# Sliding-window attention by row tiles, with the mask added on the vector engine

### What does this kernel compute?

```python
def _L0_attn_ref(x, w_qkv, w_out):           # x: (4, 256, 256) f32
    B, S, E = x.shape
    H, D = (NUM_HEADS, HEAD_DIM)             # 16 heads of 16, window 64
    qkv = x @ w_qkv.T
    qkv = qkv.reshape(B, S, 3, H, D).transpose(2, 0, 3, 1, 4)
    q, k, v = (qkv[0], qkv[1], qkv[2])
    o = _sliding_window_attention(q, k, v)   # softmax over keys 0 to 64 behind the query
    o = o.transpose(0, 2, 1, 3).reshape(B, S, E)
    return o @ w_out.T
# x = layernorm(x + _L0_attn_ref(x, w_qkv, w_out)); then cross attention, ...
```

### Which lines change?

Two fills become one group of eight heads (four groups a batch). The queries' and keys' 128 partitions are taken as four tiles of 32 rows, each holding two heads; the keys are stored twice (`kx`), once with the even heads' rows and once with the odd heads', the rest zero. A product of 32 rows gives both heads' scores, 256 columns, and each row tile writes its own PSUM bank. VectorE reads the four banks, adds the mask and writes to SBUF; maximum and exponential then work from SBUF. The values stay padded, but with the even head in columns 0 to 15 and the odd one in columns 16 to 31, so that two heads accumulate into one 32-row output tile and the output projection contracts over 256 instead of 512. GpSimd puts together the values of the shifted window instead of a third projection. The first loads are cut into queries', keys' and values' weights with their own semaphores, only the identity, masks and parities of the constants come early, and the layer norm's second half moves into the first group of the next batch.

```diff
-FILLS = 8
 D0P = 32
+QUADS = P // D0P
+GROUPS = KT * TPB
+H0F = H0 // KT
...
         qT = U3.cut(2, KT, S)
-        kmask = U3.cut(2, KT, 8, S)
-        sm = U3.cut(4, 4, P)
-        PT = U3.cut(4, 4, P)
+        kx = U3.cut(2, 2, 2, KT * 2 * WIN)
+        sm = U3.cut(4, H0F, P)
+        PT = U3.cut(2, H0F, P)
+        vpad = U3.cut(2, 3, H0 * D0P)
+        w_o0 = U3.cut(KT, E)
+        oT = U3.cut(KT, S)
...
+        mx = sb("mx", [P, 4, H0F])
+        rsum = sb("rsum", [P, 4, H0F])
+        rinv = sb("rinv", [P, 4, H0F])
...
+        def on_act(n):
+            return n % GROUPS in (1, 2)
+        def pt_done(n):
+            count = sum(on_act(i) == on_act(n) for i in range(n + 1))
+            return G["a_pt_act" if on_act(n) else "a_pt_dve"], count
...
             load(xT[:, :, 0:S], d["xT"][:, :, 0:S], "ld_x")
-            load(w_qkv[:, :, :], d["w_qkv"], "ld_attn0")
-            load(cst[:, :], d["cst"], "ld_const")
+            for n, part in enumerate(("ld_q0", "ld_k0", "ld_v0")):
+                load(w_qkv[:, :, n * E:(n + 1) * E], d["w_qkv"][:, :, n * E:(n + 1) * E], part)
+                if n == 1:
+                    load(cst[:, 0:C_BLK], d["cst"][:, 0:C_BLK], "ld_k0")
             load(xT[:, :, S:B * S], d["xT"][:, :, S:B * S], "ld_rest")
-            load(w_o0, d["w_o0"], "ld_wo0")
-            load(x_row[:, :, :], d["x"].rearrange("(t p) e -> p t e", p=P), "ld_xrow")
+            load(w_o0, d["w_o0"], "ld_rest")
+            load(x_row[:, :, :], d["x"].rearrange("(t p) e -> p t e", p=P), "ld_rows")
...
-            for n in range(FILLS * B + 8):
-                b, i = divmod(n, FILLS)
-                if n < FILLS * B:
+            def a_mixed_values(b):
+                pool.wait_ge(G["a_v_sb"], b + 1)
+                real = lambda w, lo, hi: vpad[lo:hi, b % 2, w, :].rearrange("p (h c d) -> p h c d", c=4, d=D0)[:, :, 0:4:3, :]
+                pool.wait_ge(G["a_norm"], GROUPS * b + 1)
+                for j, (w, lo, hi) in enumerate(((1, 0, WIN), (0, WIN, P))):
+                    g.tensor_copy(real(2, lo, hi), real(w, lo, hi)).then_inc(G["a_vmix"], 1)
+                    pool.wait_ge(G["a_vmix"], 2 * b + j + 1)
+            for n in range(NG + 1):
+                b, i = divmod(n, GROUPS)
+                if i == 1 and b < B:
+                    a_mixed_values(b)
+                if i == 0 and b > 1:
+                    for t in range(TPB):
+                        rstd_of(2 * (b - 2) + t)
+                if n < NG:
                     pool.wait_ge(G["a_rinv"], n + 1)
                     g.tensor_tensor(sm[:, n % 4, :, :], sm[:, n % 4, :, :],
-                                    rinv[:, n % 8, :].unsqueeze(2).broadcast_to([P, 4, P]), ALU.mult).then_inc(G["a_norm"], 1)
-                if i == 5 and b > 0:
-                    for t in range(TPB):
-                        rstd_of(2 * (b - 1) + t)
-            pool.wait_ge(G["a_y"], B)
+                                    rinv[:, n % 4, :].unsqueeze(2).broadcast_to([P, H0F, P]), ALU.mult).then_inc(G["a_norm"], 1)
+            for t in range(TPB):
+                rstd_of(2 * (B - 1) + t)
...
+                a.activation(qT[:, b % 2, :, :], PS[6][:, :].rearrange("p (k t) -> p k t", k=KT), ACT.Copy,
                              scale=float(D0) ** -0.5).then_inc(G["a_q_sb"], 1)
...
+            def a_keys(b):
+                act.wait_ge(G["a_k"], b + 1)
+                if b == 0:
+                    act.wait_ge(G["ld_k0"], 32)
+                src = PS[7 if b == 0 else 6][:, :].rearrange("p (n a c) -> p n a c", a=2, c=WIN)
+                for j in range(2):
+                    a.activation(kx[:, b % 2, j, :, :].rearrange("p a (n c) -> p n a c", c=WIN), src, ACT.Copy,
+                                 scale=parity[:, j:j + 1]).then_inc(G["a_k_sb"], 1)
...
+            def a_values(b):
+                act.wait_ge(G["a_v"], b + 1)
+                if b == 0:
+                    act.wait_ge(G["const_set"], 2)
+                if b >= 2:
+                    act.wait_ge(G["a_o"], b - 1)
+                a.activation(vpad[:, b % 2, 0:2, :].rearrange("p w (h c d) -> p (w h) c d", c=4, d=D0)[:, :, 0:4:3, :],
+                             PS[6][:, :].rearrange("p (h c d) -> p h c d", c=2, d=D0), ACT.Copy).then_inc(G["a_v_sb"], 1)
...
+                a.activation(oT, PS[7][:, :].rearrange("p (k t) -> p k t", k=KT), ACT.Copy).then_inc(G["a_o_sb"], 1)
+            def a_weightsT(n):
+                act.wait_ge(G["a_pt"], n + 1)
+                a.activation(PT[:, n % 2, :, :], PS_T[:, :, :].rearrange("p w (h q) -> p (w h) q", q=P),
+                             ACT.Copy).then_inc(G["a_pt_act"], 1)
             a_query(0)
-            a_keys1(0, 0)
-            a_values(0, 5, S, 0)
-            a_keys1(0, 1)
-            for n in range(FILLS * B + 8):
-                b, i = divmod(n, FILLS)
-                if i == 0 and 0 < b < B:
-                    a_keys1(b, 1)
-                if n < FILLS * B:
+            a_keys(0)
+            a_values(0)
+            for n in range(NG + 4):
+                b, i = divmod(n, GROUPS)
+                if n < NG:
                     act.wait_ge(G["a_max"], n + 1)
-                    if n >= 4:
-                        act.wait_ge(G["a_pt"], n - 3)
-                    for h in range(4):
-                        a.activation(sm[:, n % 4, h, :], PS[n % 3][:, h * P:(h + 1) * P], ACT.Exp, bias=mx[:, n % 8, h:h + 1],
-                                     accum_out=rsum[:, n % 8, h:h + 1]).then_inc(G["a_exp"], 1)
-                if 3 <= n < FILLS * B + 3 and n % 2 == 0:
-                    act.wait_ge(G["a_pt"], n - 2)
-                    a.activation(PT[:, (n - 3) % 4, :, :], PS[4][:, :].rearrange("p (h q) -> p h q", h=4),
-                                 ACT.Copy).then_inc(G["a_pt_odd"], 1)
-                if i in (0, 4) and b > 0:
-                    a_outT(b - 1, i // 4)
-                if i == 3 and b < B:
-                    act.wait_ge(G["a_v12"], b + 1)
-                    a_values(b, 6, 0, 1)
-                    a_values(b, 6, E, 2)
-                if i == 3 and b >= 2:
+                    for h in range(H0F):
+                        a.activation(sm[:, n % 4, h, :], sm[:, n % 4, h, :], ACT.Exp, bias=mx[:, n % 4, h:h + 1],
+                                     accum_out=rsum[:, n % 4, h:h + 1]).then_inc(G["a_exp"], 1)
+                if 1 <= n <= NG and on_act(n - 1):
+                    a_weightsT(n - 1)
+                if i == 3 and b + 1 < B:
+                    a_values(b + 1)
+                if i == 0 and b + 1 < B:
+                    a_query(b + 1)
+                if i == 1:
+                    if b > 0:
+                        a_outT(b - 1)
+                    if b + 1 < B:
+                        a_keys(b + 1)
+                if i == 2 and b >= 2:
                     xT_copy(0, b - 2)
-                if i == 6 and b + 1 < B:
-                    a_query(b + 1)
-                if i == 7 and b + 1 < B:
-                    a_keys1(b + 1, 0)
-                    a_values(b + 1, 5, S, 0)
             xT_copy(0, B - 1)
...
+            def a_mask(n):
+                dve.wait_ge(G["a_s"], n + 1)
+                if n >= 4:
+                    dve.wait_ge(G["a_pt"], n - 3)
+                mask = cst[:, C_WMASK + n % TPB * P:C_WMASK + (n % TPB + 1) * P].unsqueeze(1).unsqueeze(1)
+                v.tensor_tensor(sm[:, n % 4, :, :].rearrange("p (r j) k -> p r j k", j=2),
+                                PS_S[:, :, 0:2 * P].rearrange("p r (j k) -> p r j k", j=2),
+                                mask.broadcast_to([P, QUADS, 2, P]), ALU.add).then_inc(G["a_add"], 1)
+            def a_max(n):
+                dve.wait_ge(G["a_add"], n + 1)
+                v.tensor_reduce(mx[:, n % 4, :], sm[:, n % 4, :, :], AX, ALU.max, negate=True).then_inc(G["a_max"], 1)
+            def a_rinv(n):
+                dve.wait_ge(G["a_exp"], H0F * (n + 1))
+                v.reciprocal(rinv[:, n % 4, :], rsum[:, n % 4, :]).then_inc(G["a_rinv"], 1)
+            def a_weightsT(n):
+                dve.wait_ge(G["a_pt"], n + 1)
+                v.tensor_copy(PT[:, n % 2, :, :], PS_T[:, :, :].rearrange("p w (h q) -> p (w h) q", q=P)).then_inc(G["a_pt_dve"], 1)
+            def a_ln(b):
+                if b == 0:
+                    dve.wait_ge(G["ld_rows"], 32)
+                dve.wait_ge(G["a_y"], b + 1)
+                done = []
+                for t in range(2 * b, 2 * b + 2):
+                    v.tensor_tensor(res[:, t % 4, :], PS[7][:, t % TPB * E:(t % TPB + 1) * E], x_row[:, t, :], ALU.add).then_inc(G["a_y_sb"], 1)
+                for t in range(2 * b, 2 * b + 2):
+                    dve.wait_ge(G["a_y_sb"], t + 1)
+                    done.append(step(v.bn_stats(stats[:, t % 4, :], res[:, t % 4, :])))
+                for t in range(2 * b, 2 * b + 2):
+                    dve.wait_ge(G["dve_step"], done[t % TPB])
```

(241 more changed lines are left out.)

78 lines of the change are left out of this document (20 added, 58 removed).

### What does the profiler show before the change?

One profiled execution on the slowest core, in us unless ns is written; L12 is line 12 of the kernel. 1 busy time (PEld: TensorE's weight loads), 2 busy tenths in 40 slices (PEclk: granted clock), 3 DMA queues, 4 the chain that ended last, 5 costly groups with the idle time before them and its releaser, 6 DMA issues.

```text
span 924.5 us, 13935 instructions
## 1 busy us (share of the span) xinstructions
PE 773.4 (84%) x4892; PEld 604.4 (65%) x4893; DVE 447.6 (48%) x1072; ACT 389.0 (42%) x1107; POOL 236.4 (26%) x388
## 2 busy tenths in 40 slices
PE   4988888889889889867789999999887629999980
PEld 3554556878888878854568787878776515666650
DVE  1524344746667657467835454444415642222224
ACT  2846553545345335336546555455522012222212
POOL 2423230401302202104502223233311351222224
PEclk9989998999899999989959999999999659999995
DMA  9990000012022120050010000000038021111114
GB/s 339 367 292 1 1 1 1 1 72 72 1 72 72 36 79 30 1 227 1 1 69 1 2 1 2 1 1 1 1 124 354 24 81 35 46 45 40 47 36 139
DMA packets 31442, 62.75 MB, mean 68 GB/s; under 512 B 2676, under 2 KB 26040, under 8 KB 29080
## 3 DMA queue, kind: packets, MB, share of 16 engines
q1 hardware_dynamic: 29368, 56.74, 17.6%
q0 software_dynamic: 2016, 5.22, 1.6%
HBM read 46.51 MB, written 15.55 MB: 67 GB/s over the span
## 4 chain that ended last, share of the span: by engine, by line
PE 63%; DVE 16%; ACT 10%; POOL 5%; issue 4%; DMA 2%; SPq 0%; POOLq 0%; DVEq 0%; ACTq 0%
PE bank L1512 63%; DVE U_split L1056 4%; ACT arena L893 2%; ACT U_split L692 2%; POOL xs L589 2%; ACT arena L668 1%; DVE arena L1158 1%; DVE stats L1006 1%; DVE arena L1159 1%; POOL rstd L506 1%; DMA cst<-in_cst 1%; DVE res L1016 1%; DVE fh L1213 1%; ACT arena L647 1%; DVE arena L1210 1%
## 5 line engine op out<-in xcount | busy, mean ns | idle before, releaser
L1512 PE MATMUL bank<-arena 128*128 (+9 forms) x1468 | 271.8, 368 | 21.2 <-ACT arena L653 10.9
L1512 PE MATMUL bank<-U_split 128*128 128x256 f32 (+3 forms) x1488 | 222.9, 306 | 21.5 <-POOL U_split L532 13.7
L1512 PEld LDWEIGHTS bank<-U_split 128*128 128x128 f32 x1488 | 201.2, 201 | 35.2 <-issue 22.7
L1512 PEld LDWEIGHTS bank<-arena 128*128 128x128 f32 (+3 forms) x1468 | 155.0, 157 | 84.3 <-issue 48.9
L1512 PEld LDWEIGHTS bank<-cst,arena 128*128 128x128 f32 (+1 forms) x626 | 74.8, 144 | 64.8 <-issue 38.0
L1512 PE MATMUL bank<-cst,arena 128*128 128x128 f32 (+1 forms) x626 | 93.5, 280 | 21.8 <-DMA arena<-xs 11.8
L564 POOL TENSOR_SCALAR arena<-arena,dri 128x128 f32<-128x128 f32 (+1 forms) x128 | 52.4, 428 | 143.0 <-DVE dri L1277 143.0
L893 ACT ACTIVATE arena<-bank,dmx 128x128 f32<-128x128 f32 (+1 forms) x128 | 52.4, 417 | 74.2 <-DVE dmx L1311 74.2
L1056 DVE TENSOR_TENSOR U_split<-bank,U_split 128x512 fp32r<-128x512 f32 (+2 forms) x72 | 39.0, 555 | 82.1 <-ACT U_split L692 82.1
L503 POOL TENSOR_SCALAR rstd<-mv 128x1 f32<-128x1 f32 x48 | 13.1, 273 | 243.7 <-DVE mv L1007 233.6
L692 ACT ACTIVATE U_split<-bank 128x512 fp32r<-128x512 f32 (+2 forms) x76 | 37.1, 504 | 64.9 <-PE bank L1512 64.9
(11 more groups left out here) (197 smaller groups left out, 1139.5 us busy)
## 6 DMA issues: line engine op xcount, KB each, us to landing
arena<-in_w_exp SPq DMA_DIRECT2D x8, 1536.0 KB, 14.0
xs<-arena SPq DMA_DIRECT2D x8, 1032.0 KB, 13.9
arena<-in_ctxT SPq DMA_DIRECT2D x4, 1601.0 KB, 6.4
arena<-in_ctx SPq DMA_DIRECT2D x4, 1536.0 KB
arena<-in_w_f SPq DMA_DIRECT2D x3, 1024.0 KB, 11.7
arena<-xs SPq DMA_DIRECT2D x23, 129.0 KB, 2.0
w_x<-in_w_x SPq DMA_DIRECT2D x9, 256.0 KB, 6.5
arena<-in_w_oh SPq DMA_DIRECT2D x1, 2048.0 KB, 8.2
```

The source lines that it names most:

```text
L1512: return nc.tensor.matmul(o, w, x, start=start, stop=stop, **k)
```

### How fast was the old version?

| what | value |
|---|---|
| time, median of 3 | 917.15 us |
| profiled execution, span | 924.5 us |
| TensorE (PE) busy in the span | 773.4 us (84%) |
| VectorE (DVE) / ScalarE (ACT) / GpSimd (POOL) busy | 447.6 / 389.0 / 236.4 us |
| PE busy in 60 to 80, 80 to 100, 100 to 120, 120 to 140 us | 15.79, 17.18, 17.49, 17.42 of 20 us |
| ACT busy in the same windows | 10.98, 10.26, 11.41, 11.61 us |
| DVE busy in the same windows | 9.17, 6.64, 7.57, 9.29 us |
| granted PE clock, mean of the same windows | 0.89, 0.94, 0.91, 1.00 |

### What was predicted before the run?

TensorE was taken to bound the sliding attention, then a ScalarE and VectorE loop. Start near 7 us, four batches 92 us and drain some 11 us end the stage near 110 us, 38 earlier: 917 - 38 = 879 us, range 860 to 899.

### What happened to the run time?

Change in run time: -4.2%.

The changed kernel took 878.51 us (median of four, 877.77 to 881.21), the kernel before 915.24 us beside it (four runs, 912.04 to 918.27). The ratio is 0.9583, with a 95% interval of 0.9532 to 0.9634: 36.7 us less. The profile of before came from a long execution (span 924.5 us; the four timed ones took 912 to 918), so its total is not to be set against the 876.1 us of the profile after; stretches inside the sliding attention are. A profiled execution is not longer in itself: the profiled span of the changed kernel, 876.1 us, is no longer than its times.

A forecast was written before the change was run, and what follows sets the result against it.

The forecast's parts named there:

- Row tiles overlap: Sliding attention's scores: products in four row tiles run in parallel, cutting scores from about 9.5 to 2 us per batch.
- TensorE bounds it: Layer 1's sliding attention before the change: TensorE sets the time, busy for 79 to 88% of most 20 us windows.
- The binding loop of ScalarE and VectorE: Sliding attention after the change: maximum, exponentials, reciprocal bind, next maximum queued behind the reciprocal; 4.4 us per group.
- Group and batch: Sliding attention: 5 to 6 us per group with further copies and layer norm, 20 to 24 us per batch, 23 taken.
- The allowance for a slower clock: Sliding attention's batches: TensorE runs slower after idling, so 23 us per batch is taken from 20 to 24.
- The way in and the way out: Sliding attention's ends: projections start near 7 us, four batches take 92 us, the last group drains in some 11 us.
- The start: First projections of the sliding attention: smaller first loads start them about 4 us earlier, near 7 us.
- The stage's end: End of the sliding attention, where the cross attention's projections begin: near 110 us instead of 148.5, 38 us earlier.
- The gain carries through: Everything behind the sliding attention: ordered as before, starting from the same waits, so the whole kernel gains 38 us.

### Why was the prediction right, and where its steps missed?

The forecast of 879 us, range 860 to 899, met a measured 878.51 us, 36.7 us below before. The main cause is the one it named: TensorE's work in the sliding attention was cut, from 110 to 69 us at the full clock by the profiles. With unread products of about that amount (45 us for the 41 us) put back into the changed kernel it took 907.9 us, 29 us more than without by the times and 26 us by the ratios to the kernel before; with four fifths of it put back (34 us) it was 19 or 17 us. The ratios behind this have intervals of about 7 us to either side. That the total came out within 1 us is partly luck: its terms were further off, in opposite directions.

- **Row tiles overlap: right.** Four products of 32 rows by 256 columns were through in 0.71 us, where the same one after another would take about 1.7 us, an estimate from a 512-column product's 0.86 us. The forecast's 2 us a batch for scores was 2.8 us (0.71 and 0.69 us a group).
- **"TensorE bounds it" before: true only in part.** Leaving the mask products out of the kernel before, 32 times 0.22 to 0.25 us of TensorE work, moved its time by 2 us (ratio 0.9976, 0.9937 to 1.0014). TensorE was full between two or three fixed waits a batch, about 5 us in sum, and ran at 1.2 GHz behind some of them; of 5.6 us of work less in the profiled stage, 2.9 us became idle time and 1.5 us went to the low clock. A busy share of 85% was not a full engine.
- **The binding loop of ScalarE and VectorE: the right engine, the reason right in part.** ScalarE took over, with 17.7 busy of 20 us. In the first groups, where its copies fit into its waits, the loop of maximum, exponentials and reciprocal does set the pace: 4.55 us a group (reciprocals at 19.41 and 23.96 us), forecast 4.4. Over a whole batch it is of little weight: with the maximum moved ahead of the reciprocal the stage was 3.1 us shorter, the kernel took 877.9 us (0.6 us less by the times, 4 us by the ratios, within the noise), and ScalarE was as busy. Its sum of work binds, 3.1 us for the eight exponentials of a group and 5.6 us of copies a batch, 18 us of the 19.4 us that a batch took.
- **Group and batch: too long.** Forecast 5 to 6 us a group and 23 us a batch, 92 us for four. Measured 4.7 us a group; from the first mask addition to the last it was 70.3 us. The allowance for a slower clock was put here, and more than half of the low clock fell behind the last group.
- **The way in and the way out: the term that was mis-sized.** The sum had the batches follow the start at once and gave the last group 11 us. In fact 8.4 us passed between the first projection and the first mask addition, and 23.1 us between the last and the last batch's transposes, 8.9 us more than before: a group of twice the size passes every engine alone at the end, TensorE waits, and from 95 us on it works at 1.2 GHz. The output projection took 3.8 us there and 2.0 us in the middle.
- **The start: 5.3 us instead of 7.** With the old first loads put back the first projection came 3.5 us later (at 8.8 us, against 10.9 us in the profile of before, whose load of the constants was 1.7 us longer), the stage ended 4.5 us later and the kernel took 886.5 us, 8 us more by the times and 3 us by the ratios.
- **The stage's end: 110 forecast, 107.1 measured**, because the too long batches and the too short ends cancelled.
- **"The gain carries through": yes.** 41.4 us in the profiled stage, 36.7 us in the medians, 38 us forecast. Behind the stage the profile of before took 776.0 us and that of the changed kernel 769.0 us, the former with the clock at its lower level from about 462 to 481 us, the latter for some 7 us of the same code, which the change leaves alone. The eight profiles of this case have 768.0 to 776.8 us there, and variants of the changed kernel lie at both ends, so this belongs to the execution and not to the change.

With all of TensorE's work back, and some 4 us more, the kernel was still about 11 us faster than before, with the old loads too (907.7 against 919.3 us). By the traces this is the new order: a batch then took 27.6 to 28.0 us instead of 34.2, with no idle time on TensorE. Less what the surplus costs where TensorE is full, some 22 to 26 us of the gain of 37 to 38 us are the work; the rest is the order, with the loads' few microseconds lost in the spread. Which part of it does this (larger groups, the queries' own bank, the outputs of a batch in one bank) was not taken apart.

### What carries over to other kernels?

When a product contracts over few features, packing it into row tiles can pay more than zero-masking a full-height operand: here it was worth some 22 to 26 us of 917 together with the smaller projections. Before crediting a cut of TensorE work in full, look in the timeline for the waits that stand once per batch: work removed between them can be lost to a longer wait and a lower clock. And in a pipeline of few large groups, add up the first group's way in and the last group's way out by themselves; with half as many groups of twice the size the way out grew from 14.2 to 23.1 us.

### What did the runs show of the hardware?

- Where work was taken away, TensorE spent more time at the lower clock: of the stage 14.8 us were at 1.2 GHz before, 17.2 us without the mask products, 22.3 us after the change, and 11.2 us with the whole work put back, where TensorE had no gap between 40 and 100 us and a clock of 1.00 in all three windows. The Trainium skill, "TensorE: Matmul & The Clock Gate", section "What's actually happening", states that the default is throttled and that activity releases the throttle; by that rule, the trace agrees.
- One instruction over two banks costs little less than two instructions. The records say more than there is (1.01 us for ScalarE's copy of 128x1024 and 1.22 us for VectorE's, against 0.65 and 0.66 us for one of 128x512), since those of instructions in a row overlap. From start to start ScalarE took 0.90 us against twice 0.47 to 0.49, VectorE 1.13 us against twice 0.58.
- An exponential of 128x128 with its sum read took 0.385 us from start to start out of SBUF (eight in 3.08 us), and 0.34 to 0.35 us out of PSUM before (starts at 62.41, 62.76, 63.10 and 63.45 us). The mean records say the opposite (390 and 190 ns out of SBUF against 427 and 266 ns): out of PSUM they grew from 0.43 to 0.53 us between 21.7 and 26.9 us while their starts stayed 0.34 us apart, so the spacing is to be read and not the record.
